# Batch 1's attention ordered by query chunk, with chunk 2's layers behind attention placed inside chunk 3's heads

## The diff under test

- In batch 1 the groups go by query chunk: the four head groups of chunk 2, then those of chunk 3 (`group`). Batch 0 keeps its order.
- `EARLY_CHUNKS` is 3: chunk 2's heads, output projection, norm, router, experts and output are steps in batch 1's pairs too, in bank 7, during chunk 3's groups. Behind attention only chunk 3 is left.
- The steps of chunks 0 and 1 are set closer (their last TensorE step is after pair 114 instead of 125), and those of chunk 2 lie after pairs 101 to 125: 36 entries in the TensorE table instead of 25. The pairs with `t % 8` of 3 and 4 hold none, as before.
- The norm of these chunks is taken from an SBUF copy of the turned chunk (`t1_copy`, on VectorE) instead of from the PSUM bank, so the bank is free after the copy.
- Waits that guard buffers that chunk 2 uses again are added.

```diff
--- before.py
+++ after.py
@@ -154,21 +154,29 @@
 BRANCH_AT = 66
 
 
+EARLY_CHUNKS = NC - 1
 EARLY = {
-    "pe": {69: ("heads", 0, None), 71: ("heads", 1, None), 73: ("out", 0, None), 77: ("out", 1, None), 79: ("t1", 0, None),
-           85: ("t2", 0, None), 87: ("t1", 1, None), 93: ("logits", 0, 0), 94: ("logits", 0, 1), 95: ("t2", 1, None),
-           97: ("logits", 1, 0), 98: ("logits", 1, 1), 101: ("scores", 0, None), 103: ("z", 0, None),
-           105: ("weights", 0, None), 109: ("scores", 1, None), 111: ("z", 1, None), 112: ("back", 0, 0), 113: ("back", 0, 1),
-           117: ("weights", 1, None), 119: ("turn", 0, None), 120: ("back", 1, 0), 121: ("back", 1, 1),
-           125: ("turn", 1, None)},
-    "dve": {141: ("heads_hi", 0), 142: ("heads_lo", 0), 144: ("heads_hi", 1), 145: ("heads_lo", 1), 148: ("attn_add", 0),
-            156: ("attn_add", 1), 161: ("stats", 0), 166: ("rows", 0), 173: ("hi", 0), 174: ("lo", 0), 176: ("stats", 1),
-            180: ("rows", 1), 188: ("pick", 0), 189: ("drop", 0), 193: ("hi", 1), 194: ("lo", 1), 195: ("total", 0),
-            197: ("pick", 1), 198: ("drop", 1), 199: ("share", 0), 203: ("total", 1), 205: ("score_copy", 0),
-            207: ("share", 1), 208: ("z_copy", 0), 212: ("zs", 0), 213: ("zs_hi", 0), 216: ("zs_lo", 0),
-            220: ("score_copy", 1), 225: ("z_copy", 1), 229: ("add", 0), 237: ("zs", 1), 238: ("zs_hi", 1),
-            239: ("zs_lo", 1), 240: ("out_copy", 0), 244: ("add", 1), 252: ("out_copy", 1)},
-    "act": {190: ("exp", 0), 201: ("exp", 1)},
+    "pe": {69: ("heads", 0, None), 71: ("out", 0, None), 72: ("heads", 1, None), 74: ("t1", 0, None),
+           77: ("out", 1, None), 78: ("t2", 0, None), 80: ("t1", 1, None), 81: ("logits", 0, 0), 82: ("logits", 0, 1),
+           85: ("t2", 1, None), 87: ("z", 0, None), 88: ("logits", 1, 0), 89: ("logits", 1, 1), 90: ("scores", 0, None),
+           93: ("weights", 0, None), 94: ("z", 1, None), 95: ("scores", 1, None), 96: ("back", 0, 0),
+           97: ("back", 0, 1), 98: ("weights", 1, None), 101: ("heads", 2, None), 103: ("out", 2, None),
+           104: ("back", 1, 0), 105: ("back", 1, 1), 106: ("t1", 2, None), 109: ("turn", 0, None), 110: ("t2", 2, None),
+           112: ("logits", 2, 0), 113: ("logits", 2, 1), 114: ("turn", 1, None), 117: ("z", 2, None),
+           119: ("scores", 2, None), 120: ("weights", 2, None), 121: ("back", 2, 0), 122: ("back", 2, 1),
+           125: ("turn", 2, None)},
+    "dve": {139: ("heads_hi", 0), 140: ("heads_lo", 0), 143: ("attn_add", 0), 145: ("heads_hi", 1), 147: ("heads_lo", 1),
+            149: ("t1_copy", 0), 151: ("stats", 0), 154: ("rows", 0), 155: ("attn_add", 1), 157: ("hi", 0),
+            158: ("lo", 0), 161: ("t1_copy", 1), 163: ("stats", 1), 165: ("pick", 0), 166: ("drop", 0), 167: ("rows", 1),
+            171: ("hi", 1), 172: ("lo", 1), 173: ("total", 0), 174: ("share", 0), 175: ("z_copy", 0), 179: ("pick", 1),
+            180: ("drop", 1), 181: ("score_copy", 0), 185: ("total", 1), 186: ("share", 1), 187: ("zs", 0),
+            188: ("zs_hi", 0), 189: ("z_copy", 1), 190: ("zs_lo", 0), 191: ("score_copy", 1), 195: ("add", 0),
+            197: ("zs", 1), 198: ("zs_hi", 1), 199: ("zs_lo", 1), 203: ("heads_hi", 2), 204: ("heads_lo", 2),
+            207: ("attn_add", 2), 211: ("add", 1), 213: ("t1_copy", 2), 215: ("stats", 2), 218: ("rows", 2),
+            219: ("out_copy", 0), 221: ("hi", 2), 222: ("lo", 2), 227: ("pick", 2), 228: ("drop", 2),
+            229: ("out_copy", 1), 233: ("total", 2), 234: ("share", 2), 235: ("z_copy", 2), 239: ("score_copy", 2),
+            241: ("zs", 2), 243: ("zs_hi", 2), 244: ("zs_lo", 2), 245: ("add", 2), 251: ("out_copy", 2)},
+    "act": {169: ("exp", 0), 183: ("exp", 1), 231: ("exp", 2)},
 }
 
 
@@ -482,7 +490,7 @@
 
         def beside(r, c):
 
-            return r == 2 or (r == 3 and c < QC)
+            return r == 2 or (r == 3 and c < EARLY_CHUNKS)
 
         def stage_bank(usual, r, c):
 
...
@@ -527,7 +535,7 @@
                     "keys": ("k_raw", i - QC + 1), "values": ("v_copied", i + 1), "q_norms": ("maxes_ready", 2 * i - 1),
                     "k_norms": ("maxes_ready", 2 * i), "bound": ("bound_ready", i + 1), "spread": ("minus_c_ready", i + 1),
                     "heads_end": ("ao_lo_ready", i + 1), "out_end": ("x_attn", i + 1),
-                    "t1_end": ("normalized", norm_at(LN_FFN1B, i) + 1), "t2_end": ("xn_ready", nth_hi(LN_FFN1B, i)),
+                    "t1_end": ("t1_copied", QC + i + 1), "t2_end": ("xn_ready", nth_hi(LN_FFN1B, i)),
                     "logits_end": ("logit_step", route_at(3, i) + 1), "scores_end": ("score_ready", route_at(3, i) + 1),
                     "z_end": ("z_copied", NC + i + 1), "weights_end": ("zs_ready", NC + i + 1),
                     "back_end": ("x_done", i + 1), "turn_end": ("out_copied", i + 1)}[name]
...
@@ -588,26 +596,32 @@
 
         def heads_bank(c):
 
-            return EARLY_BANK if c < QC else 2 + c
+            return EARLY_BANK if c < EARLY_CHUNKS else 2 + c
 
         def out_bank(c):
 
-            return EARLY_BANK if c < QC else c - QC
+            return EARLY_BANK if c < EARLY_CHUNKS else c - QC
 
         BOUND = EARLY_BANK
         UNITS = G4 * QC * KB * 2
 
+        def group(n):
+
+            b, i = n // (QC * G4), n % (QC * G4)
+            return (b, i // QC, i % QC) if b == 0 else (b, i % G4, i // G4)
+
         def unit(u):
 
 
-            i, qc, diagonal = u // 2 % KB, u // (2 * KB) % QC, u % 2
-            return u // (4 * KB) % G4, qc, i // 2 + (qc if diagonal else 1 - qc) * (KB // 2), (i + u) % 2
+            g, qc = group(u // (2 * KB))[1:]
+            i, diagonal = u // 2 % KB, u % 2
+            return g, qc, i // 2 + (qc if diagonal else 1 - qc) * (KB // 2), (i + u) % 2
 
         EARLY_UNITS = 2
 
         def heads_whole(c):
 
-            return QC * G4 * (c // QC) + QC * (G4 - 1) + c % QC + 1
+            return max(n for n in range(NB * G4 * QC) if group(n)[0] == c // QC and group(n)[2] == c % QC) + 1
 
         SLOTS = 4
 
...
@@ -1100,7 +1112,7 @@
                 fast = eng.value_load(small_scores[0:1, 0:1], min_val=0, max_val=1)
                 with eng.If(fast):
                     attn_units(2 * BRANCH_AT, NB * UNITS)
-                    attn_heads(1)
+                    last_heads(NC - 1)
                 with eng.Else():
                     eng.wait_ge(s["exped"], 2 * BRANCH_AT)
                     eng.wait_ge(s["pv_done"], UNITS // 2)
...
@@ -1494,35 +1506,27 @@
                     .then_inc(s["x_attn"], 1)
 
             def early_head_hi(c):
+                if c >= QC:
+                    for g in range(G4):
+                        eng.wait_ge(s[f"stack{g}_loaded"], stacks_in(g, 1))
                 eng.wait_ge(s["ao_t_ready"], c + 1)
                 eng.tensor_copy(xn_hi[:, chunk(c)], bank[:, heads_bank(c), :]).then_inc(s["ao_hi_ready"], 1)
-
-            def early_rows(c):
-                k = norm_at(LN_FFN1B, c)
-                b = k % 2
-                tiles = bank[:, t1_bank(LN_FFN1B, c), :].rearrange("p (t d) -> p t d", d=D)
-                eng.wait_ge(s["offset_ready"], k + 1)
-                eng.wait_ge(s["t2_ready"], k - 1)
-                for t in range(TPC):
-                    last = eng.tensor_scalar(xt[:, b, t, :], tiles[:, t, :], rstd[:, b, t:t + 1],
-                                             offset[:, b, t:t + 1], ALU.mult, ALU.add)
-                last.then_inc(s["normalized"], 1)
 
             def early_hi(n, c):
                 eng.wait_ge(s["t2_ready"], norm_at(n, c) + 1)
                 eng.tensor_copy(xn_hi[:, chunk(c)], bank[:, t2_bank(n, c), :]).then_inc(s["xn_hi_ready"], 1)
 
-            def first_t1_copy(c):
-                k = norm_at(LN_ATTN, c)
-                eng.wait_ge(s["t1_ready"], nth_t1(LN_ATTN, c))
+            def first_t1_copy(n, c):
+                k = norm_at(n, c)
+                eng.wait_ge(s["t1_ready"], nth_t1(n, c))
                 eng.wait_ge(s["t2_ready"], k - 1)
-                eng.tensor_copy(xt[:, k % 2], bank[:, t1_bank(LN_ATTN, c), :].rearrange("p (t d) -> p t d", d=D))\
+                eng.tensor_copy(xt[:, k % 2], bank[:, t1_bank(n, c), :].rearrange("p (t d) -> p t d", d=D))\
                    .then_inc(s["t1_copied"], 1)
 
-            def first_stats(c):
-                k = norm_at(LN_ATTN, c)
+            def first_stats(n, c):
+                k = norm_at(n, c)
                 b = k % 2
-                eng.wait_ge(s["t1_copied"], c - QC + 1)
+                eng.wait_ge(s["t1_copied"], c - QC + 1 if n == LN_ATTN else QC + c + 1)
                 for t in range(TPC):
                     last = eng.bn_stats(stats[:, b, t, :], xt[:, b, t, :])
                 last.then_inc(s["stats_step"], 1)
...
@@ -1571,11 +1576,15 @@
                 k = NC + c
                 eng.wait_ge(s["z_ready"], k + 1)
                 eng.wait_ge(s["k_lo_ready"], 2 * NC)
+                if c >= 2:
```

(55 more changed lines are left out.)

## What the kernel has to compute

```
x = x + L1_attn(layernorm(x))
x = x + 0.5 * L1_ffn(layernorm(x))

# L1_attn: qh, kh, vh have 16 heads of 8 features
scores = einsum('bhqd,bhkd->bhqk', qh, kh) / sqrt(128)
scores = clip(scores) * exp(-0.0001 * |q - k|)
attn = softmax(clip(scores), axis=-1)
out = einsum('bhqk,bhkd->bhqd', attn, vh).reshape(B, S, 128) @ Wo

# L1_ffn: 10 experts, 8 of them true, top 2, rank 16
probs = softmax(x @ gate_w.T); weights, selected = top_k(probs, 2)
nw = weights of the true ones, normalised; ew = spread over the 8 experts
z = einsum('td,erd->ter', x, lora_A)
out = x @ base_w.T + base_b + 2 * einsum('ter,te,eor->to', z, ew, lora_B)
```

## The kernel as it stood

| | |
|---|---|
| median of 3 runs | 718.98 us (718.4 to 720.99) |
| the profiled execution | 717.83 us, span 716.0 us |
| busy share of the span | PE 87%, ScalarE 75%, VectorE 69%, GpSimd 40% |
| exponentials of attention (L1070) | 256, median 1.142 us; the first starts at 406.7 us, the last at 671.9 us |
| batch 1's attention, about 540 to 673 us | granted clock 1.00 |
| behind attention, 673 to 716 us | PE busy 27.17 us, ScalarE 10.37 us, VectorE 17.18 us; granted clock 0.64 |

### One profiled run, no edit

How to read it: one execution, slowest core, us unless ns; L and a number is a source line. 1 busy time by engine, 2 the same in 40 slices (tenths; PEclk the granted TensorE clock), 3 DMA queues, 4 the chain that set the end, 5 groups by cost and what they waited for, 6 DMA issues and landing times.

```text
span 716.0 us, 11190 instructions
## 1 busy us (share of the span) xinstructions
PE 619.9 (87%) x3623; PEld 363.7 (51%) x3623; DVE 493.0 (69%) x1277; ACT 540.5 (75%) x745; POOL 284.8 (40%) x307
## 2 busy tenths in 40 slices
PE   3898998979999899999998499998978988989667
PEld 2576666657766677777776223332322222323244
DVE  4889888879988899899898445466643454534343
ACT  4665566666867767677477599999999999999622
POOL 3377467676776766564656311231400010000010
PEclk9999999999999999999999699999999999999955
DMA  9100432322333223333420896000089600000001
GB/s 245 54 1 1 136 103 93 99 84 93 104 99 94 90 91 106 103 106 116 115 93 18 191 198 184 1 1 1 1 156 193 124 1 1 1 1 16 17 2 29
DMA packets 32382, 56.64 MB, mean 79 GB/s; under 512 B 4752, under 2 KB 13424, under 8 KB 30944
## 3 DMA queue, kind: packets, MB, share of 16 engines
q1 hardware_dynamic: 31136, 55.48, 29.4%
q0 software_dynamic: 224, 0.34, 0.2%
q10 hardware_dynamic: 960, 0.07, 0.1%
HBM read 35.72 MB, written 3.38 MB: 55 GB/s over the span
## 4 chain that ended last, share of the span: by engine, by line
PE 29%; issue 21%; ACT 19%; DVE 15%; POOL 14%; DVEq 0%; POOLq 0%; ACTq 0%
ACT raw_w L1070 14%; POOL act_parts L796 9%; PE bank L2139 7%; PE bank L1811 4%; PE bank L2107 3%; DVE act L1354 3%; PE bank L1813 3%; PE bank L1812 3%; DVE bank L1343 2%; DVE up L1332 2%; POOL rstd L743 2%; DVE stats L1192 1%; PE bank L1965 1%; PE bank L1962 1%; PE bank L1875 1%
## 5 line engine op out<-in xcount | busy, mean ns | idle before, releaser
L1070 ACT ACTIVATE raw_w<-bank,minus_c 128x1024 f32<-128x1024 f32 x256 | 259.7, 1159 | 6.2 <-PE bank L2107 5.5
L796 POOL TENSOR_TENSOR act_parts<-act,act_parts 128x512 fp32r<-128x512 f32 x128 | 167.9, 1315 | 104.3 <-ACT act_parts L996 102.6
L996 ACT ACTIVATE act_parts<-act 128x512 fp32r<-128x512 f32 x128 | 80.8, 632 | 98.0 <-DVE act L1354 97.8
L1650 DVE TENSOR_TENSOR bank<-bank,fix 128x256 f32<-128x256 f32 x128 | 55.6, 434 | 119.7 <-PE bank L2107 119.7
L1811 PE MATMUL bank<-xn_parts,w_hi 128*128 128x512 f32 x256 | 109.4, 427 | 12.4 <-DVE up L1332 9.8
L1332 DVE TENSOR_SCALAR up<-bank,b_up 128x512 f32<-128x512 f32 x128 | 95.4, 745 | 24.1 <-PE bank L1813 22.0
L1813 PE MATMUL bank<-xn_parts,w_hi 128*128 128x512 f32 x256 | 101.5, 397 | 0.0
L1812 PE MATMUL bank<-xn_parts,w_lo 128*128 128x512 f32 x256 | 100.9, 394 | 0.0
L1354 DVE SCALAR_TENSOR_TENSOR act<-up,bank 128x512 f32<-128x512 f32 x128 | 86.8, 678 | 0.0
L982 ACT ACTIVATE bank<-bank,b_gate 128x512 f32<-128x512 f32 x112 | 73.0, 652 | 10.4 <-PE bank L1813 10.1
L2139 PE MATMUL bank<-raw_w,act 128*9 128x512 f32 x512 | 66.9, 595 | 15.0 <-ACT raw_w L1070 14.9
(11 more groups left out here) (252 smaller groups left out, 989.6 us busy)
## 6 DMA issues: line engine op xcount, KB each, us to landing
grow<-scores SPq DMA_DIRECT2D x48, 256.0 KB, 3.2
early<-scores SPq DMA_DIRECT2D x32, 256.0 KB, 3.1
raw_w<-scores SPq DMA_DIRECT2D x32, 256.0 KB, 3.2
raw_w<-in_gate_up SPq DMA_DIRECT2D x4, 512.0 KB, 9.2
w_lo<-gelu_parts SPq DMA_DIRECT2D x8, 256.0 KB, 5.4
w_lo<-act_parts SPq DMA_DIRECT2D x8, 256.0 KB, 5.6
w_hi<-gelu_parts SPq DMA_DIRECT2D x6, 256.0 KB, 4.6
w_hi<-act_parts SPq DMA_DIRECT2D x6, 256.0 KB, 5.5
```

What stands on the lines that cost most here:

```text
L796: pool.tensor_tensor(act_lo[:, j % NACT, :], act[:, j % NACT, :], act_hi[:, j % NACT, :].bitcast(F32), ALU.subtract).then_inc(s["lo_ready" ...
L996: eng.activation(act_hi[:, j % NACT, :], act[:, j % NACT, :], ACT.Copy).then_inc(s["hi_ready"], 1)
L1070: eng.activation(probs[:, u % NP, :], pair, ACT.Exp, bias=minus_c[:, b:b + 1])\
```

## Expected

ScalarE's exponentials were taken to set the time until about 673 us, then a chain of single steps over all engines. The sum was 718.98 - 8 (tail) + 2.6 (attention) = 713.6 us, range 710.0 to 717.5.

## Timing with the edit

The kernel now needs 1.1% less time.

The changed kernel takes 712.65 us (median of 6 runs, 711.3 to 714.66) against 720.47 us for the kernel before on the same chip; the ratio is 0.9892 with a 95% interval of 0.9857 to 0.9928. The profiled execution has a span of 709.0 us, 7.0 us less than the 716.0 us before.

The account below looks back on a forecast made before the run.

Parts of the forecast that it names:

- The stretch behind attention: Behind the last exponentials: with chunk 2 taken out of the chain, the tail gets 8 us shorter.
- The first term: Tail's router: with chunk 3 alone it starts where chunk 2's did or about 1 us sooner, 5.3 us saved.
- The second: Tail after the scores: chunk 3 alone needs its own z, weighting and expert products, 3 us less.
- Attention: Batch 1's pairs: with chunk 2's steps added, ScalarE waits longer for scores, 2.6 us in the sum.
- The price of chunk 2's steps: Batch 1's pairs: some 11 us more TensorE work, 36 steps instead of 25, costs ScalarE 2.5 us more waiting.
- TensorE's free time: 150 us of batch 1: TensorE has 21.75 us free, so some 11 us more fits, leaving half the slack.
- the limit that the forecast named as the other way to come out: Chunk 3's pairs: TensorE, over 90% busy, limits; ScalarE waits some 9 us more, 720 us or more; slower given 0.07.

## Review

### Why the forecast was right in time, and which step of it was not

**The main cause.** The gain comes in the main from chunk 2's chain leaving the stretch behind attention. From the last exponential's start to the end the kernel took 44.1 us and now takes 36.6 us, 7.5 us less. One profiled execution was taken of each of eight kernels: with chunk 2 behind attention that stretch took 42.5 to 44.3 us in four of them, with chunk 2 inside 36.6 to 37.1 us in the other four. With chunk 2 put back behind attention and all else of the change kept it was 44.3 us.

**What that is worth in the whole time is less certain: 3.5 to 7 us.** The kernel with chunk 2 put back took 716.67 us against 721.07 us before (ratio 0.994, 0.9916 to 0.9964). So it kept 4.4 us of the gain, and 3.5 us separate it from the changed kernel's ratio of 0.9892. A near copy of the changed kernel, with one VectorE result issued two units later and no wait of TensorE from it, took 709.74 us where the kernel before, with three late VectorE results of its table issued earlier, took 716.75 us on the same chip: 7.0 us. Why the two pairs differ is open; the first compares runs of two sessions, and the intervals of the ratios are 3 to 5 us wide.

**The stretch behind attention: forecast 8 us shorter, measured 7.5.** The first term said that chunk 3's router would start 5.3 us sooner; counted from the start of attention's last products it starts after 17.9 us instead of 22.5, so 4.6 us. The second said that the expert products save 3 us; the last copy starts 7.3 us sooner in all, so 2.7 us. Both terms were right in kind and a little large.

**Attention: forecast 2.6 us longer, measured 1.7 us shorter. This step failed.** It priced the added steps and took the old steps as they stood. In the trace of before, TensorE stood 1.0 us in front of chunk 1's router and 1.2 us in front of a product, each time for a VectorE result placed at the same pair as the step that reads it or needs its bank. The new table places these results one to two pairs ahead, which the diff shows and the forecast did not look at. Moving three VectorE entries two units earlier in the kernel before, and nothing else, took the time from 720.52 to 716.75 us (ratio 0.9952, 0.9929 to 0.9975); ScalarE's waits in batch 1 fell from 3.1 to 1.3 us. By the medians these 3.8 us cover about what the kernel with chunk 2 put back kept of the gain. By the traces, batch 1's attention went from 131.7 to 129.7 us, so 2.0 us of them lie there. Another 0.7 us of the 1.7 lie in batch 0, which the change leaves alone, and are chance as far as is known.

**The price of chunk 2's steps was over-sized too: 1 to 2 us, forecast 2.5** (2.6 in the sum). From batch 1's first exponential to its last there are 129.7 us with the late results mended and chunk 2 outside, and 130.7 us in the changed kernel. With chunk 2 put back there were 131.3 us, 2.5 of them a wait of ScalarE beside a drop of the clock; without it the price is 1.9 us, an estimate. The forecast added up the passes at their full length, 11 us; they overlap, and TensorE's busy time in batch 1 rose by 6.6 us, from 114.6 to 121.2 us. It also counted 25 steps in the old table, which has 24. TensorE's free time was enough, as forecast, but only just: 27 products more, 6.2 us of busy time, made batch 1's attention 5.9 us longer, 136.6 against 130.7 us, and the kernel 3.4 us slower by the ratios. So the limit that the forecast named as the other way to come out, TensorE as what attention waits for, lies right behind this change.

**Why the steps cost so little.** They avoid the pairs in which bank 7 holds the sums being normalised. With eight of them one pair earlier, TensorE waited eight times about 1.1 us for the normalising, ScalarE's waits went from 1.2 to 9.7 us, and the time was 720.49 us, level with the kernel before at 721.07. TensorE had the same instructions and nearly the same busy time, 122.07 against 121.23 us; it was not its load. The Trainium skill says on the page "Trainium Architecture — The Big Picture", section "Inside one NeuronCore", that each engine has its own instruction stream and that engines meet only through semaphores. The eight waits agree: while TensorE waits 1.1 us for VectorE, the scores behind it in its stream wait too, and ScalarE with them.

**What the order did.** With batch 1's groups by query chunk and nothing else, the time was 720.18 against 721.07 us, ratio 1.0004 (0.9981 to 1.0027). It makes the move possible and by itself brings nothing beyond that interval.

**Why the sum came out near: in part luck.** The time was 713.6 us forecast against 712.65 us measured, but the gain was 5.4 us forecast against 7.8 measured. The forecast subtracted from 718.98 us; the kernel before took 720.47 us when both were timed, and that hides 1.5 us of the miss. In the profiled executions the gain was 7.0 us, and it parts as follows: attention came out 4.3 us better than forecast (2.0 for the late results, about 1.5 for the price, 0.7 in batch 0); against that stood 0.5 us of the stretch behind it, and a start that came 2.2 us later, with the load of the vectors landing 8.8 us after its issue instead of 6.3. In the near copy it landed after 6.5 us and the span was 706.7 us instead of 709.0. How the other five runs of the changed kernel started is not known. Whether the landing depends on the kernel or on the chip and the hour is open.

**What stays open.** The three entries brought 3.8 us in the medians, but attention shrank by only 1.9 us in the profiled executions, 265.2 to 263.3. The stretch behind it was also 1.6 us shorter, 42.5 against 44.1 us, with TensorE's clock back at 0.96 between 705 and 711 us where it was 0.50 before, and that may be chance. Drops of the clock behind a stand may be another part: one execution had such a drop right behind the 1.0 us stand, the kernel before in its profiled one had not, and no run made it at will. The copy for the norm and the closer spacing were not run alone.

### What to carry to other kernels

When two chains share an engine's queue, first list what that engine waited for, not how full it is: results placed at the same pair as their readers cost at least as much here (3.8 us in the medians for three entries, 2.0 us in the traces) as 36 steps in place of 24 (1 to 2 us for 6.6 us of busy time). Price added work by what it adds to the engine's busy time: passes that overlap came to 6.6 us here and not to their added lengths of 11 us. When forecasting a rewritten schedule, compare for every old step the distance from its input to its reader in both tables; the cost of the new steps is only half of the sum. Keep steps off the slots where their shared buffer is still being read: eight waits of 1.1 us took back some 7 us of a gain of 7.8 us.

### What the runs showed of the hardware

TensorE's granted clock can fall inside a stretch where it is busy most of the time. With the order alone, it was busy 3.06 of 4 us, then stood 0.99 us for VectorE, and the clock was 0.67 from 606 to 610 us and 0.50 from 610 to 614 us; eight products took 1.88 us instead of 1.04 and ScalarE lost 3.5 us. With chunk 2 put back it was 0.57 from 547 to 551 us, behind 4 us with TensorE busy 1.51 us, and with eight steps one pair earlier it was 0.57 from 546 to 550 us, behind 4 us with TensorE busy 2.07 us; in both TensorE had waited for an exponential, 2.35 and 1.58 us. The Trainium skill, page "TensorE: Matmul & The Clock Gate", Part 1, says that the clock is throttled by default and that activity releases it, with 1.2 and 2.4 GHz as the two levels. The windows with 1.51 and 2.07 us busy agree. The stand of 1.0 us does not settle it: the kernel before stood as long in its profiled execution, with TensorE busy 3.02 and 3.01 of 4 us around it, and its clock did not drop.

In the changed kernel the last stretch is at the lower level from some 6 us behind the last exponential's start on: the granted clock was 1.00 from 673.5 to 677.5 us, 0.64 to 681.5 us and 0.50 from there to the end. The whole stretch:

```profile
673.50:709.00 35.50, 15.46 (x53) 8.92 (x53) 9.51 (x39) 5.39 (x12) 1.70 (x4) 0.57 0.03 9
```

TensorE is busy 15.46 of 35.5 us there at a granted clock of 0.57. Before it was 27.17 of 43 us at 0.64. With one chunk fewer in it the mean clock is lower still, and the parts of chunk 3's own chain did not get quicker: a first pass of a product took 0.80 us both before and after there, against 0.50 us in attention.
